# Moving the first chunk's projections into the first stage, casts to ScalarE, and fewer stack loads

## The diff under test

- The projections of the first chunk (0 the query, 1 the key) move from turns 8 and 10 to turns 7 and 8; in a turn they stand ahead of the transposition of `prod` and of the cumulative sum. Their splits move to turns 8 and 9.
- The cast that makes the second bf16 part (`part2`) moves from VectorE to ScalarE, for all eight parts.
- The cast of the maxima rows (`mrows`) moves from VectorE to ScalarE, with a semaphore of its own.
- A stack is loaded by three DMAs of 48, 32 and 16 rows in place of six of 16 rows; for queries the source is broadcast.
- The constants of the model behind `ORDER` change, so `ORDER` itself does.

```diff
-FIRST_STACKS, NEXT_STACKS = 8500, 15500
+FIRST_STACKS, NEXT_STACKS = 0, 7500
-    dve = 1500.0
+    dve = 2500.0
...
+PART_TURNS = {NT - 1: (0,), NT: (1,)}
+SPLIT_TURNS = {NT: (0,), NT + 1: (1,)}
...
-STACK_LOADS = 2 * SLOTS
+STACK_LOADS = 2 * MROWS
...
             def load_stacks(g, c, landed):
                 for w, stack in enumerate((q_stack, k_stack)):
-                    for slot, part0 in enumerate((Q_PART, K_PART)[w]):
-                        sp.dma_start(stack[slot * HD:(slot + 1) * HD, g, c, :, :].rearrange("p h n -> p (h n)"),
-                                     spread[w, part0, c, g]).then_inc(landed, 16)
+                    row = 0
+                    for copies in range(MROWS, 0, -1):
+                        if w == 0:
+                            src = spread[w, MROWS - copies, c, g].unsqueeze(1).broadcast_to([HD, copies, G * BANK])
+                        else:
+                            src = spread[w, 0:copies, c, g].rearrange("k d n -> d k n")
+                        sp.dma_start(stack[row:row + copies * HD, g, c, :, :].rearrange("p h n -> p (h n)"), src)\
+                            .then_inc(landed, 16)
+                        row += copies * HD
...
-                if n == NT:
-                    project_part(0)
+                for part_n in PART_TURNS.get(n, ()):
+                    project_part(part_n)
                 if 0 <= n - 2 < NT:
                     turn_prod(n - 2)
                 if 0 <= n - 1 < NT:
                     cumulate(n - 1)
-                if n == NT + 2:
-                    project_part(1)
...
             def use_ring(use):
                 if use >= RING:
-                    pe.wait_ge(ring_read, use - RING + 1)
+                    if USES[use - RING][1] is None:
+                        pe.wait_ge(mrows_ready, USES[use - RING][0] + 1)
+                    else:
+                        pe.wait_ge(ring_read, MAXIMA_DONE[use - RING])
...
+            def second_part(n):
+                hf, c, w = PROJECTIONS[n]
+                act.wait_ge(rest1, n + 1)
+                nc.scalar.copy(part[w][hf][:, 1, c * BANK:(c + 1) * BANK], rest[:, n % 2, :]).then_inc(part2, 1)
...
-                if n == NT + 1:
-                    first_part(0)
+                for part_n in PART_TURNS.get(n, ()):
+                    first_part(part_n)
+                for part_n in SPLIT_TURNS.get(n, ()):
+                    second_part(part_n)
...
+            def read_rows(use):
+                u = USES[use][0]
+                act.wait_ge(pe_ring, use + 1)
+                if u >= 2:
+                    act.wait_ge(max_landed[u - 2], 16)
+                nc.scalar.copy(mrows[:, u % 2, :], bank[use % RING][0:MROWS * G, :]).then_inc(mrows_ready, 1)
...
+                if kind == RING_USE and USES[n][1] is None:
+                    read_rows(n)
                 if kind == PROJECT:
                     first_part(n)
+                    if n > 2 * NI:
+                        second_part(n - 1)
                 elif kind == VALUES:
+                    if n == 0:
+                        second_part(2 * NI * NC - 1)
                     read_values(n)
...
-            def other_parts(n):
+            def rest_of(n):
...
-                dve.wait_ge(rest1, n + 1)
-                nc.vector.tensor_copy(part[w][hf][:, 1, c * BANK:(c + 1) * BANK], rest[:, n % 2, :]).then_inc(part2, 1)
...
-                if n == NT + 2:
-                    other_parts(0)
+                for part_n in SPLIT_TURNS.get(n, ()):
+                    rest_of(part_n)
...
-                    nc.vector.tensor_copy(mrows[:, of % 2, :], bank[number % RING][0:MROWS * G, :])\
-                        .then_inc(ring_read, 1)
```

More of the change, by code:

```diff
@@ L115 @@
 USES = ring_uses()
+MAXIMA_DONE = [sum(n is not None for _, n in USES[:use + 1]) for use in range(len(USES))]
 UNIT_READY = [USES.index((u, None)) + 1 for u in range(NU)]
 RING_USE, PAIR, WEIGH, PROJECT, VALUES = "ring use", "pair", "weigh", "project", "values"
-FIRST_STACKS, NEXT_STACKS = 8500, 15500
+FIRST_STACKS, NEXT_STACKS = 0, 7500
 def attention_order():
@@ L421, in seq_preln_kernel @@
             sem(n) for n in ("ss_ready", "norm_ready", "var2_ready", "std2_ready"))
+        mrows_ready = sem("mrows_ready")
         ring_read, exp_ready, masks_ready, maxp_ready, ot_ready = (
@@ L483, in _ @@
                 g, c = divmod(un, NC)
-                sp.wait_ge(ring_read, UNIT_READY[un])
+                sp.wait_ge(mrows_ready, un + 1)
                 sp.dma_start(q_stack[KROWS:KROWS + MROWS, g, c, :, :],
@@ L719, in turn_o @@
                 if t == 0:
-                    pe.wait_ge(ring_read, len(USES))
+                    pe.wait_ge(ring_read, MAXIMA_DONE[-1])
+                    pe.wait_ge(mrows_ready, NU)
                 if t >= 2:
@@ L903, in _ @@
                                              scale=lnw[:, 1, i:i + 1]).then_inc(wu_ready, 1)
-                if n == NT + 1:
-                    first_part(0)
+                for part_n in PART_TURNS.get(n, ()):
+                    first_part(part_n)
+                for part_n in SPLIT_TURNS.get(n, ()):
+                    second_part(part_n)
             nc.scalar.activation(std1[:, :], mv2[:, :, 1], ACT.Sqrt, bias=eps[:, 0:1]).then_inc(std1_ready, 1)
-            for n in range(1, 2 * NC):
+            for n in range(EARLY, 2 * NC):
                 first_part(n)
+            for n in range(EARLY, 2 * NC):
+                second_part(n)
             def read_values(t):
@@ L1137, in _ @@
                     norm_u(n - 3)
-                if n == NT + 2:
-                    other_parts(0)
-            for n in range(1, 2 * NC):
-                other_parts(n)
+                for part_n in SPLIT_TURNS.get(n, ()):
+                    rest_of(part_n)
+            for n in range(EARLY, 2 * NC):
+                rest_of(n)
             dve.wait_ge(std1_ready, 1)
@@ L1153, in maxima @@
                 if use >= RING:
-                    dve.wait_ge(ring_read, use - RING + 1)
+                    dve.wait_ge(ring_read, MAXIMA_DONE[use - RING])
                 mask = C_MASK + S - (i + 1) * P + k * BANK
@@ L1162, in split_max @@
                 p, full = u % 2, mpart[:, u % 2, 0, :, :]
-                dve.wait_ge(ring_read, use + 1)
+                dve.wait_ge(ring_read, MAXIMA_DONE[use])
                 if u >= 2:
@@ L1187, in _ @@
                 if kind == PROJECT:
-                    other_parts(number)
+                    rest_of(number)
                 if kind != RING_USE:
@@ L1191, in _ @@
                 of, n = USES[number]
[L1192 to L1195, removed]
-                    nc.vector.tensor_copy(mrows[:, of % 2, :], bank[number % RING][0:MROWS * G, :])\
-                        .then_inc(ring_read, 1)
-                else:
+                if n is not None:
                     maxima(number)
```

## The program it belongs to

```python
x = x + spectral(_layernorm(x))      # 16 heads of 16: FFT, unit length, cumulative sum of kv, product, inverse FFT, W_o
u = _layernorm(x)
h = _rmsnorm(u, ln1_w)
q, k, v = (h @ W.T for W in (Wq, Wk, Wv))          # 16 heads of 16
probs = softmax(causal(q @ k.T / 4))
mod = 0.1 * tanh((probs @ v) @ Wo.T @ A)
h = _rmsnorm(u, ln2_w)
gate = silu(h @ W_in.T + mod * (h @ A) @ B)
x = x + u + (gate * (h @ W_up.T)) @ W_down.T
```

## Baseline

| | |
|---|---|
| time, median of 3 runs | 293.76 us (292.64 to 294.65) |
| the profiled execution's own time | 292.76 us |
| span of its trace | 291.0 us, mean granted TensorE clock 0.982 |
| busy: TensorE, VectorE, ScalarE, GpSimd | 263.5, 200.5, 141.6, 33.0 us |
| DMA issues: `spread`, `q_stack`, `k_stack` | 8 of 384 KB, 48 of 64 KB, 48 of 64 KB |

### One profiled run, no edit

One profiled execution on the slowest core, in us unless ns is written; L12 is line 12 of the kernel. 1 busy time (PEld: TensorE's weight loads), 2 busy tenths in 40 slices (PEclk: granted clock), 3 DMA queues, 4 the chain that ended last, 5 costly groups with the idle time before them and its releaser, 6 DMA issues.

```text
span 291.0 us, 4760 instructions
## 1 busy us (share of the span) xinstructions
PE 263.5 (91%) x1594; PEld 150.9 (52%) x1594; DVE 200.5 (69%) x657; ACT 141.6 (49%) x241; POOL 33.0 (11%) x31
## 2 busy tenths in 40 slices
PE   0899978796979699999999999999999999999996
PEld 0656645343534233344334433442466777778996
DVE  3077898677879978998988988983457364436111
ACT  2233464632336045658964896478745545344000
POOL 0882201156000000800000000000000000000000
PEclk9999999999999958999999999999999999999999
DMA  6940000036375145992000000000000000000111
GB/s 156 354 160 0 3 0 1 0 119 202 114 260 139 40 110 145 391 198 41 17 14 2 2 5 0 2 2 0 3 1 2 0 0 2 0 0 0 56 36 56
DMA packets 13728, 19.18 MB, mean 66 GB/s; under 512 B 2616, under 2 KB 10776, under 8 KB 13704
## 3 DMA queue, kind: packets, MB, share of 16 engines
q1 hardware_dynamic: 13704, 18.87, 22.2%
HBM read 14.37 MB, written 4.19 MB: 64 GB/s over the span
## 4 chain that ended last, share of the span: by engine, by line
PE 56%; DVE 14%; issue 8%; ACT 7%; SPq 7%; DMA 5%; POOL 2%; DVEq 0%; ACTq 0%; POOLq 0%
PE pair L763 12%; PE pv L710 10%; PE bank L679 9%; PE pair L693 9%; PE bank L809 8%; SPq L465 4%; ACT region_a L943 3%; DMA region_e<-in_fwk_t 2%; PE pair L699 2%; DVE junk L1156 2%; DMA spread<-region_c 2%; PE pv L763 2%; SPq L455 1%; POOL region_e L998 1%; DVE region_a L1067 1%
## 5 line engine op out<-in xcount | busy, mean ns | idle before, releaser
L1156 DVE CUSTOM_DVE_ANT_0 junk<-bank,cst 128x512 bf16<-128x512 f32 (+1 forms) x192 | 95.8, 553 | 12.2 <-PE bank L679 11.6
L943 ACT ACTIVATE region_a<-pair 128x1024 f32<-128x1024 f32 (+3 forms) x96 | 74.0, 814 | 44.1 <-PE pair L699 28.8
L679 PE MATMUL bank<-k_stack,q_stack 96*128 96x512 bf16 (+1 forms) x192 | 53.6, 343 | 6.7 <-DMA k_stack<-spread 4.2
L693 PE MATMUL pair<-q_stack,k_stack 99*128 99x512 bf16 (+3 forms) x192 | 51.6, 338 | 1.0 <-ACT region_a L943 1.0
L710 PE MATMUL pv<-region_a,vals 128*32 128x512 f32 (+3 forms) x384 | 41.1, 500 | 0.1
L679 PEld LDWEIGHTS bank<-k_stack,q_stack 96*128 96x128 bf16 x192 | 16.8, 99 | 45.7 <-DVE mpart L1156 30.6
L693 PEld LDWEIGHTS pair<-q_stack,k_stack 99*128 99x128 bf16 x192 | 17.8, 100 | 17.2 <-ACT region_a L943 7.6
L699 PE MATMUL pair<-later_b,ident_b 128*128 128x128 bf16 x128 | 25.2, 219 | 0.0
L809 PE MATMUL bank<-w_down_hi,hidden 128*128 128x256 f32 x128 | 22.9, 283 | 0.0
L974 ACT ACTIVATE vals<-pair 128x512 f32<-128x512 f32 x16 | 9.5, 596 | 21.9 <-PE pair L773 21.9
L809 PEld LDWEIGHTS bank<-w_down_hi,hidden 128*128 128x128 f32 x128 | 19.6, 189 | 0.0
(11 more groups left out here) (137 smaller groups left out, 390.1 us busy)
## 6 DMA issues: line engine op xcount, KB each, us to landing
spread<-region_c SPq DMA_DIRECT2D x8, 384.0 KB, 2.9
q_stack<-spread SPq DMA_DIRECT2D x48, 64.0 KB, 2.3
k_stack<-spread SPq DMA_DIRECT2D x48, 64.0 KB, 2.3
x_t<-in_xt SPq DMA_DIRECT2D x2, 512.0 KB, 7.8
region_b<-in_x SPq DMA_DIRECT2D x2, 512.0 KB, 9.1
region_c<-in_win_t SPq DMA_DIRECT2D x1, 1024.0 KB, 5.0
region_c<-in_wup_t SPq DMA_DIRECT2D x1, 1024.0 KB, 7.1
region_c<-in_wdown_t SPq DMA_DIRECT2D x1, 1024.0 KB, 10.2
```

The costliest lines, as they stand in the source:

```text
L679: nc.tensor.matmul(bank[use % RING][:, 0:keys], q_stack[0:KROWS, g, i // QT, j, i % QT * P:(i % QT + 1) * P], k_stack[0:KROWS, g, k, j, 0: ...
L693: last = nc.tensor.matmul(pair[m % 2][:, e, 0:BANK - q0], k_stack[0:KROWS + MROWS, g, b // QT, j, b % QT * P:(b % QT + 1) * P], q_stack[0: ...
L943: nc.scalar.activation(probs[:, m % PRING, :, 0:columns], pair[m % 2][:, :, 0:columns], ACT.Exp, scale=HD ** -0.5).then_inc(exp_ready, 1)
L1156: nc.vector.tensor_tensor_reduce(junk[:, use % RING, 0:keys], bank[use % RING][:, 0:keys], cst[:, mask:mask + keys], 1.0, LOWEST, ALU.add, ...
```

## Forecast, written ahead of the run

TensorE was taken as nearly always busy with unchanged work from about 110 us, so only the chain ahead of that could win or lose. The terms +4 +3 -4.2 -3.1 -2 gave -2.3 us, hence 291.5 us, range 286.5 to 296.5.

## On the chip

Change in run time: +1.4%.

The change makes the kernel slower: 297.82 us median of four runs (296.9 to 298.67) against 293.2 us (292.64 to 294.65) for the kernel before on the same chip, a ratio of 1.014 with a 95% interval of 1.0097 to 1.0184. The profiled execution took 297.4 us, its span is 295.6 us, 4.6 us more than before.

A forecast was written before the change was run, and what follows sets the result against it.

The forecast's parts named there:

- The cost of the turns: Turns 7 and 8: projections waiting for unit rows cost 2.9 and 1.9 us, of which 4 of 4.8 us count.
- the end of the stage: End of the first stage, where projection 1 had filled idle time: moving it away gives little back.
- The store of the first chunk: On the way from projections to attention: the first chunk's store comes some 3 us earlier.
- the first use: First use of the first chunk's loaded stacks, at 71.35 before: comes near 68 with half the issues.
- The new wait for the first stacks: First uses now stand ahead of the projections, so TensorE waits some 3 us there; 4 in the bad case.
- The two old waits: TensorE's waits of 2.64 and 1.54 us ahead of attention go, counted as -4.2 us.
- these terms: Between the turns and attention: +3 us for the new wait and -4.2 us for the two old waits.
- The step that failed: At 90 to 110 us: VectorE runs ahead and no longer holds back TensorE, idle there for 3.1 us; counted -3.1.
- 2 us of clock counted back: At 90 to 110 us: of the time lost to the granted clock of 0.76, 2 us come back.
- The forecast of -2.3 us: Whole kernel: the sum +4 +3 -4.2 -3.1 -2 us, giving 291.5 us.
- The strongest way to the other side: Whole kernel: turns cost the full 4.8 us, first stacks' wait 4, low clock comes anyway; 295.3 us, no separate chance given.

## Afterwards

### Why the prediction was wrong

The prediction was 291.5 us; measured were 297.82, against 293.2 before. The main cause of the outcome is the place of the two projections ahead of the transposition of `prod` and the cumulative sum in turns 7 and 8. With nothing but that move (and the splits behind it) the kernel before takes 298.36 us, 1.44% more than it does unchanged; with the projections put behind the two the changed kernel takes 294.49 us, 0.15% from the kernel before, with an interval that includes no difference; with the turns and the order put back, casts and loads kept, it takes 292.15 us, 0.5% less than before. That the move alone costs as much as the whole change, although casts and loads give 0.5% back, leaves some 0.5% for the new order by the same sum; no run has that by itself, so it is not shown.

How it works: the projection waits until VectorE has made the unit rows (queries and keys scaled to unit length), late in the turn (1.83 us in the trace), then takes 1.96 us. Its operands are there 1.3 us before VectorE is done; what it lacks is the PSUM bank it writes, which VectorE is still reading. A copy of the kernel with extra matmuls in these gaps wrote another bank there without a wait; no run gave the projection such a bank. TensorE took its work in program order, so the transposition, ready at 44.85 us, started at 47.80 behind the projection. ScalarE waits for the transposition before it takes the next square root, and VectorE, next in the chain, waits 1.9 us for that root. From ScalarE's square of token tile 7, a mark in turn 7 that all these kernels have, to the complete `u_t` the stage takes 19.4 us in place of 15.2. From the same mark to the end, and so without the start, which differs from one execution to the next, the traces show 249.0 us before, 251.8 and 253.3 with the change, 253.0 with the move alone, 250.0 with the projections behind and 248.8 with turns and order put back.

Step by step:

- The cost of the turns was put at 4 us and measured 4.2 in the first trace of the changed kernel, 5.3 in the second. The mechanism was right, and in turn 7 its size too: the transposition came 2.9 us later, as forecast. In turn 8 it lost only 0.7 us more in place of 1.9, and the rest came at the end of the stage, which was to give a little back. This is the transposition of turn 8 before the change, 6.5 us after the square of tile 7, where it came 10.1 us after it (53.91 less 43.81):

```profile
48.52 0.38 PE L577 MATMUL bank<-cst,region_d 128*128 128x128 f32 x2
```

- The store of the first chunk was to come some 3 us sooner. Its second half was issued 17.65 us after the square of tile 7 in place of 18.40, 0.75 us sooner. With half the issues the first use came 2.6 us sooner by the same mark, where 3.35 (68 for 71.35) were forecast.
- The new wait for the first stacks was put at 3 us and measured 1.25, as projections 2 and 3 ran at half clock ahead of it and took 6.1 us in place of 3.7. With extra matmuls in the turns' waits the clock held, the projections took 3.7 us and the wait 3.8: the 3 us were about right, only split otherwise. The two old waits, 2.64 and 1.54 us for the stacks of the first and second chunk, went as forecast. From `u_t` to the first pair these terms give -1.2 us in the forecast, and the traces show +2.4 - 3.6 = -1.2 (-1.5 in the second trace). Right as a sum; the parts cannot be held against each other, since projections 4 to 7 now stand behind the first use.
- The step that failed is "VectorE, ahead by 3 to 5 us and rid of eight casts, no longer holds back 90 to 110 us", with 3.1 us of idle TensorE and 2 us of clock counted back. Behind the first pair of scores the kernel gained 0.1 us: 205.05 us to the end in place of 205.19, with TensorE idle for 3.3 us there in place of 3.1. The clock did come back in part (0.83 over that stretch in place of 0.76; 0.75 in the second trace), and the time did not follow. In the eight traced executions of these kernels the time from the first pair to the end is 204.9 to 206.1 us, whatever stands ahead of it. With the turns and the order put back and only the casts and loads changed it is 205.4 us, so the relief of VectorE by itself gains nothing there either.

Why VectorE was not ahead: the maxima follow TensorE, and TensorE follows the one list (`ORDER`). Between groups of ring uses of unit 0 now stand projections 4 to 7 as well as tiles of values, so that its 16 maxima take from 72.8 to 85.8 us, 12.9 us where they took 7.8. In every one of the eight traces, 25 matmuls of the ring precede the first pair, and VectorE has begun 23 maxima when that pair starts, with its casts or without them. VectorE is thus exactly as far as before, and the wait for the maxima is there again: the weight loads of the ring uses wait 7.3 us for them, before 7.6. What frees VectorE by a few casts does not let it run ahead of work that the list has not yet given it. The stretch at the lower clock came again behind that wait.

The forecast of -2.3 us with the 5.1 us of that one step taken out is +2.8 us, and from the square of tile 7 to the end the first trace shows +2.8. That it fits to a tenth is luck: the second trace shows +4.3, chiefly as its turns took 5.3 us more. The remaining 1.8 us of the span's 4.6 lie ahead of that mark, in code that is the same.

The strongest way to the other side was named: 295.3 us by full cost of the turns, a longer wait and the low clock. Its sign was right, and its size too small, since its gain from VectorE was still counted.

On the clock, the Trainium skill's page "TensorE: Matmul & The Clock Gate", section "Part 1: The HAM clock gate", says that the throttled state is the default and activity lifts it. The traces agree: the granted clock was 0.66 between 60 and 70 us where TensorE had waited in the turns ahead, and 1.00 with extra matmuls in those waits.

### What to carry to other kernels

An idle slot on an engine that works in order can only be filled by work that can start when the slot opens, with its inputs made and the bank it writes read out; placed ahead of a link of the loop's chain, work that has to wait delays the chain by its wait and its length, while the same work behind that link cost 0.15% here in place of 1.4%. A producer that is relieved runs ahead only if the order hands it work sooner, so count what each engine has been given at a common mark before a later idle stretch is booked as gain. To see where a difference arises, measure from mark to mark, not from the start.

### What the runs showed of the hardware

- Half clock was no loss here, where the next thing waits for a DMA anyway: full clock made two projections 2.4 us shorter, the wait behind them 2.5 us longer, and the kernel no faster (299.13 and 298.6 us). The kernel at full clock there had a shorter stretch of half clock later (0.91 from 70 to 90 us), so no run shows one without any.
- The start differs from one execution to the next. The first eight rows of the projections of `x_t` took 3.70 us in four traces and 5.78 to 6.25 us in four others, with the same instructions up to there, and the square of tile 7 came at 42.0 to 42.5 or 43.5 to 44.0 us accordingly. This is the timeline of the changed kernel:

```profile
11.74 6.25 PE L567 MATMUL pair<-region_a,x_t 128*128 128x512 f32 x8 [0.68 <-ACT region_a L844]
```

  and this that of the kernel with the projections behind:

```profile
12.19 3.70 PE L567 MATMUL pair<-region_a,x_t 128*128 128x512 f32 x8 [0.68 <-ACT region_a L844]
```

  The rows of the clock show 1.00 for both, though 6.25 us for eight is what the same shape takes at half clock elsewhere (6.10). The Trainium skill's page "TensorE: Matmul & The Clock Gate", section "Part 1: The HAM clock gate", says that the number of slow matmuls at a kernel's start varies from run to run and that their penalty is under 1% of a typical span. The 2 us here are 0.7% of the span, which agrees, and not small beside the 4.6 us that were to be explained. The kernel before, the one with turns and order put back, the one with the order alone put back and the one with the projections behind had the short start in their traces, the others the long one; whether that is chance, four and four traces can't tell. That one kernel can vary by as much the times of the kernel before show: at the same granted clock, 0.970 or 0.971 over the whole run, its executions took 293.06 to 295.35 us.
- With three loads per stack each landed later (medians of 3.3 to 3.6 us, those of 64 KB as late as those of 192 KB, in place of 2.3 for 64 KB in six loads), but six issues took 3.8 us (from 63.99 to 67.73) where the twelve before took from 62.95 to past 69.5, so the stack was whole sooner.
